# Prefetches spread over the tiles, one store for a tile's maxima, and the division moved from GpSimd to VectorE

## The chip, the cores and the metric

The kernel runs as one program on the 8 cores of one Trainium2 chip. Four cores (0, 2, 4, 6) have the role LOW, four (1, 3, 5, 7) the role HIGH; the four HIGH cores finish their part after some 585 us, so the time is set by the LOW cores. The metric is the device time of the slowest core in microseconds, median over runs. PE is TensorE (matmul), PEld its weight load, DVE is VectorE, ACT is ScalarE, POOL is GpSimd, SP is SyncE, whose queue issues most transfers.

## The reference, cut to what matters

```python
def _lofi(x, Wl_q, Wl_kv, Wl_proj, bl_proj):          # the LOW role: 6 heads of 32
    q = (x @ Wl_q)                                     # 9216 queries for each head
    xp = x.reshape(Bx, H // 2, 2, W // 2, 2, C).mean(axis=(2, 4))
    k, v = xp @ Wl_kv                                  # 2304 keys for each head
    attn = jax.nn.softmax(einsum('bhnd,bhmd->bhnm', q, k) * SCALE, axis=-1)
    out = einsum('bhnm,bhmd->bhnd', attn, v)
    return out @ Wl_proj + bl_proj
...
x = x + _L0_conv_ref(_gn(x), ...)                      # window attention (HIGH) and the above (LOW)
x = x + _L1_conv_ref(_gn(x), L1_conv_offset)           # shift by an offset, 5x5 depthwise kernel
```

Everything is float32 of shape (2, 384, 96, 96). A LOW core computes six heads of attention of 9216 queries against 2304 keys, the output projection of its 96 channels, adds its part of x (x_mine) and the bias, and then the second layer.

## The kernel before, in words

**Tiles.** In the attention stage a LOW core works through 36 tiles t = 0 to 35 (six heads by six chunks of 1536 queries). A tile has 18 blocks of 128 keys, taken two by two as nine pairs 0 to 8. A block has three score units of 512 queries.

**The maxima.** The softmax needs a maximum for each query before the scores are computed. TensorE therefore computes scores for the next tile a first time, as 27 "maxima units" (`max_unit`, L1587) that VectorE reduces from PSUM (`read_unit`, L1884), three units in each pair. After the 27th unit of a tile VectorE makes the maxima into two float16 parts (`split_max`, L1890 to L1900, into `max_split`). SP stores them (`move_max`, L1453: four transfers, one for each strip of 32 partitions) into `maxima` in DRAM, waits until they have landed, and loads them back as two rows behind the queries of the next tile (L1458, into `q_ring`). The first score matmul of tile t (`scores`, L1602) waits for that load (`m_in`). So the scores come out with the maximum subtracted and ScalarE takes their exponential (L1730).

**The lead.** The loop in which units are issued runs 3 units ahead at first. `EXTRA_AT` names three pairs, counted from tile 0, in which six units are issued and not three (a doubled pair); after them the maxima of tile t + 1 are complete at the end of pair 4 of tile t. The values (3, 12, 21) are pair 3 of tiles 0, 1 and 2.

**Two buffers of maxima.** Units go in turn to two places of two PSUM banks. TensorE can fill a place only when VectorE has read the unit before the last one; this couples the two engines closely.

**The sums.** TensorE multiplies the exponentials with v (`weigh`, L1613). The softmax's denominators are made beside it: a transfer of POOL's queue adds the odd block of a pair to the even one (`join`, L1801, 768 KB each, eight a tile), POOL adds the result to `prob_sum` (`add`, L1820, eight a tile), and TensorE folds the sum over the partitions once a tile in pair 5 (`fold`, L1622). For tile t - 1 this is finished during tile t: ScalarE copies the sum out, VectorE transposes it (`turn`, L1856, after the reads of pair 6), inverts it (`invert`, L1860), ScalarE spreads it (L1759), VectorE transposes back (`turn_back`, L1869, after the reads of pair 7), and POOL multiplies the tile's output by it (`divide`, L1828, 128x384, into `o_norm`). SP stores `o_norm` (`save_o`, L1463).

**What is loaded for later.** Before tile 0 SP's queue issues what the projection and the second layer need far later: `load_x` (12 pieces of x_mine, 12 pieces of the bias, the taps, the constants of the second layer) and `load_w_last`. They stand between the load of the maxima of tile 0 and everything that SP does for tile 1.

Each engine follows an order written out by hand; semaphores tie them together.

## Time and profile before

| what | value |
|---|---|
| median of 3 runs | 1629.35 us (1625.33 to 1638.12) |
| the profiled execution, its own time | 1627.15 us |
| its span on the slowest core, core 6 | 1625.4 us |
| spans of the other LOW cores 0, 2, 4 | 1618.1, 1615.3, 1618.1 us |
| PE busy | 1494.7 us, 92% |
| DVE busy | 1375.2 us, 85% |
| POOL busy | 1336.3 us, 82% |
| ACT busy | 1214.6 us, 75% |
| attention stage on core 6 | 202.4 to 1555.8 us |

The span counts from the first to the last instruction of a core; the time of the execution is 1.8 us longer than the longest span. In the attention stage PE's row of forty slices reads 9 nearly everywhere, so a tile's length is read first from PE, and the other engines by what they make PE wait for.

### The profile page before, as it was taken

What the parts mean: (1) busy time and instruction counts of PE and PEld (TensorE: products, weight loads), DVE (VectorE), ACT (ScalarE), POOL (GpSimd) and SP (SyncE); (2) the same over time, 40 slices, a digit from 0 to 9 for tenths busy, and PEclk for the clock granted to TensorE, in tenths of its full rate; (3) what the DMA queues carried; (4) which work ended last, traced back from release to release, by engine and by line L of the source; (5) the groups of instructions that cost most, each with busy time, mean ns of one, the idle gap of its engine ahead of it and who ended that gap; (6) DMA issues with size and microseconds to landing.
All of it is one profiled execution on the core that took longest, in us unless ns stands there. A gap on an engine that the chain in (4) does not pass through costs nothing.

```text
span 1625.4 us, 53401 instructions; the slowest of 8 cores (582.7 to 1625.4 us)
## 1 busy us (share of the span) xinstructions
PE 1494.7 (92%) x23546; PEld 798.9 (49%) x23546; DVE 1375.2 (85%) x1492; ACT 1214.6 (75%) x2214; POOL 1336.3 (82%) x654
## 2 busy tenths in 40 slices
PE   0278796999999999999999999999999999999998
PEld 0144342455544454666555665444555454554338
DVE  7868795899998998989999998998999998999153
ACT  2378374788887888888888887887888888887734
POOL 3166245899999999999999999999999999999800
PEclk9999898999999999999999999999999999999999
DMA  9857496789999989899999998999999989899865
GB/s 289 270 178 228 108 218 134 162 175 191 191 187 198 189 179 189 181 205 186 191 189 190 185 202 183 187 189 184 208 185 191 191 181 189 181 189 206 197 164 153
DMA packets 119745, 308.60 MB, mean 190 GB/s; under 512 B 63474, under 2 KB 71506, under 8 KB 118194
## 3 DMA queue, kind: packets, MB, share of 16 engines
q0 software_dynamic: 40320, 220.22, 68.3%
q1 hardware_dynamic: 76250, 83.03, 18.1%
q8 instruction: 186, 3.05, 0.7%
q10 hardware_dynamic: 2936, 1.87, 0.4%
q14 instruction: 53, 0.43, 0.1%
HBM read 57.47 MB, written 25.49 MB: 51 GB/s over the span
## 4 chain that ended last, share of the span: by engine, by line
PE 40%; POOL 22%; DMA 16%; SPq 5%; issue 2%; DVE 2%; ACT 0%; POOLq 0%; DVEq 0%
POOL prob_sum L1820 21%; PE banks L1602 12%; PE banks L1613 12%; PE banks L1587 11%; DMA probs<-probs 10%; DMA maxima<-max_split 4%; DMA q_ring<-maxima 3%; SPq L1453 2%; PE banks L1622 2%; PE banks L1654 2%; POOL probs L1801 1%; DVE part_max L1884 1%; PE banks L1054 1%; SPq L1472 1%; PE banks L1065 1%
## 5 line engine op out<-in xcount | busy, mean ns | idle before, releaser
L1884 DVE TENSOR_REDUCE part_max<-banks 128x1 f32<-128x1024 f32 x945 | 1117.9, 1217 | 115.5 <-PE banks L1587 108.2
L1730 ACT ACTIVATE probs<-banks 128x512 f32<-128x512 f32 x1944 | 1045.9, 598 | 218.2 <-PE banks L1602 216.5
L1820 POOL TENSOR_TENSOR prob_sum<-prob_sum,probs 128x1536 f32<-128x1536 f32 x245 | 946.1, 3862 | 13.6 <-DMA probs<-probs 7.4
L1602 PE MATMUL banks<-q_ring,k_ring 98*32 98x512 f16 x7776 | 671.0, 381 | 23.5 <-DMA q_ring<-maxima 22.9
L1587 PE MATMUL banks<-k_ring,q_ring 96*32 96x512 f16 (+1 forms) x8400 | 594.6, 359 | 12.3 <-PEq L1994 6.3
L1613 PE MATMUL banks<-probs,v_ring 128*32 128x384 f32 x5184 | 545.1, 487 | 0.0
L1602 PEld LDWEIGHTS banks<-q_ring,k_ring 98*32 98x32 f16 x7776 | 242.0, 96 | 311.4 <-issue 116.2
L1587 PEld LDWEIGHTS banks<-k_ring,q_ring 96*32 96x32 f16 x8400 | 257.5, 97 | 218.5 <-issue 62.0
L1801 POOL DMA_DIRECT2D probs<-probs x280 | 308.4, 1139 | 56.7 <-PE banks L1613 53.5
L1613 PEld LDWEIGHTS banks<-probs,v_ring 128*32 128x32 f32 x5184 | 181.7, 111 | 101.1 <-issue 2.0
L1820 POOL TENSOR_TENSOR prob_sum<-probs 128x1536 f32<-128x1536 f32 x35 | 122.8, 3508 | 22.6 <-issue 22.3
L1828 POOL TENSOR_TENSOR o_norm<-out_sb,recip 128x384 f32<-128x384 f32 x36 | 54.8, 1523 | 21.9 <-DVE recip L1869 21.9
L866 POOL TENSOR_TENSOR pool<-lxn 128x384 f32<-128x384 f32 x15 | 23.4, 1557 | 54.7 <-DVE pl L892 54.7
L264 PE MATMUL g_ps<-mean_sq,to_g 128*32 128x2 f32 x6 | 0.5, 191 | 60.5 <-DVE mean_sq L219 60.5
L1745 ACT ACTIVATE sum_sb<-banks 128x384 f32<-128x384 f32 x34 | 16.7, 491 | 45.4 <-PE banks L1622 45.4
L866 POOL TENSOR_TENSOR pool<-pool,lxn 128x384 f32<-128x384 f32 x30 | 42.5, 1418 | 2.4
L1622 PE MATMUL banks<-probs,ones 128*32 128x384 f32 x424 | 44.3, 485 | 0.0
L760 PE MATMUL lring_ps<-lxh,wh 128*128 128x512 f16 (+2 forms) x126 | 33.2, 357 | 9.5 <-ACT lxh L825 6.4
L1856 DVE STREAM_TRANSPOSE sum_t<-sum_sb 128x384 f32<-128x384 f32 x36 | 20.5, 569 | 24.3 <-ACT sum_sb L1754 23.9
L211 DVE BATCH_NORM_STATS2 gn_stats<-pieces 128x6 f32<-128x512 f32 x54 | 32.8, 678 | 9.7 <-DMA pieces<-x 9.7
L887 DVE TENSOR_TENSOR lxl<-lxn,lxh 128x1536 f16<-128x1536 f32 x18 | 36.2, 2019 | 0.5 <-ACT lxh L825 0.5
L817 ACT ACTIVATE lxn<-x_ring,shift,mean_rstd 128x768 f32<-128x768 f32 x30 | 31.1, 1091 | 6.5 <-DMA x_ring<-x 6.5
(151 smaller groups left out, 745.6 us busy)
## 6 DMA issues: line engine op xcount, KB each, us to landing
probs<-probs POOLq DMA_DIRECT2D x280, 768.0 KB, 7.9
x_ring<-x SPq DMA_DIRECT2D x18, 768.0 KB, 8.3
pieces<-x SPq DMA_DIRECT2D x8, 1536.0 KB, 24.0
q_ring<-q_parts SPq DMA_DIRECT2D x96, 96.0 KB, 6.2
attention_out<-o_norm SPq DMA_DIRECT2D x34, 192.0 KB
q_parts<-q_main SPq DMA_DIRECT2D x12, 384.0 KB, 4.4
probs<-attention_out SPq DMA_DIRECT2D x7, 576.0 KB, 8.4
xb<-x_mine SPq DMA_DIRECT2D x12, 288.0 KB, 6.7
```

The lines of the kernel that those rows point to most:

```text
L760: last = nc.tensor.matmul(ring_ps[row:row + rows, bank, 0:width], (wh, wl)[a][:, ct, col + first:col + first + rows], src[b][:, ct, at:at ...
L866: nc.gpsimd.tensor_tensor(pool4[:, ct, :], first, view[:, i], ALU.add).then_inc(summed, 1)
L887: nc.vector.tensor_tensor(xl[:, s % 2, ct, :], xn[:, ct, :], xh[:, s % 2, ct, :], ALU.subtract).then_inc(xl_done, 1)
L1587: last = nc.tensor.matmul(max_ps[strip * D:(strip + 1) * D, b, to:to + n], q_ring[0:3 * D, t % SLOTS, col:col + D], k_ring[0:3 * D, t // C ...
L1602: last = nc.tensor.matmul(score_ps[strip * D:(strip + 1) * D, n % SCORE_BANKS, :], k_ring[0:3 * D + 2, t // CHUNKS % 2, col:col + D], q_ri ...
L1613: last = nc.tensor.matmul(out_ps[quarter * D:(quarter + 1) * D, 0:QUARTER], v_ring[:, t // CHUNKS % 2, kb * D:(kb + 1) * D], quarter_of(t, ...
L1622: ins = nc.tensor.matmul(to[quarter * D:(quarter + 1) * D, :], ones[:, :], quarter_of(t, part, quarter), start=first, stop=last)
L1730: nc.scalar.activation(slot(t, u // PER_KB)[:, at:at + BANK], score_ps[:, n % SCORE_BANKS, :], ACT.Exp, scale=SCALE).then_inc(drained, 1)
L1801: pool.dma_start(slot(t, 2 * pair), slot(t, 2 * pair + 1), accum_op=ALU.add).then_inc(paired[turn % 3], 16)
L1820: nc.gpsimd.tensor_tensor(whole, first, slot(t, 2 * pair), ALU.add).then_inc(adds_done, 1)
L1828: nc.gpsimd.tensor_tensor(o_norm[:, t % 2, :], out_sb[:, t % 2, :], recip[:, :], ALU.mult)\
L1884: nc.vector.tensor_reduce(out, src, AX.X, ALU.max).then_inc(last_read if ends_tile(g) else max_read, 1)
```

## The change: what it does

Five things are changed together in the LOW role.

1. A tile's maxima are stored by one transfer of 128 partitions (before four of 12 partitions), so `maxima` in DRAM has another layout, and they are loaded back by two transfers, one for each of the two rows (before one for both).
2. Of the 12 pieces of x three are loaded before tile 0, and one behind each of the tiles 1 to 9. The bias follows at tile 12, the taps and constants at tile 13, `w_last` at tile 14. ScalarE adds the bias from tile 15 on, and not from tile 2.
3. The doubled pairs are 2, 5 and 12: pairs 2 and 5 of tile 0 and pair 3 of tile 1.
4. The division is an instruction of VectorE, directly behind `turn_back`, and no longer one of POOL.
5. The maxima of tile 0 are stored by SP alone, by the same single transfer; two of the four stood in ScalarE's queue.

```diff
-            for i in strips:
-                engine.dma_start(m_dram[0, :, :, i, :], max_split[32 * i:32 * i + QB, :, :]).then_inc(m_saved, 16)
+            sp.dma_start(m_dram[0], max_split[:, :, :]).then_inc(m_saved, 16)
...
-    EXTRA_AT = (3, 12, 21)
+    EXTRA_AT = (2, 5, 12)
...
-    BIAS_AFTER, BIAS_TILE = 20, 2
+    BIAS_AFTER, BIAS_TILE = 20, 15
+    X_AT_ONCE = 3
     TURN_AT, BACK_AT = 6, 7
-    DIVIDE_PAIR = 6
...
                 if t > 0:
                     sp.wait_ge(m_ready, t)
-                    for i in range(4):
-                        sp.dma_start(m_dram[t, :, :, i, :], max_split[32 * i:32 * i + QB, :, :]).then_inc(m_saved, 16)
-                sp.wait_ge(m_saved, 64 * (t + 1))
+                    sp.dma_start(m_dram[t], max_split[:, :, :]).then_inc(m_saved, 16)
+                sp.wait_ge(m_saved, 16 * (t + 1))
                 if t > 0:
 
-                    sp.wait_ge(m_in, 16 * t)
-                sp.dma_start(q_ring[3 * D:3 * D + 2, t % SLOTS, :].rearrange("s (c i r) -> s c i r", i=4, r=32), m_dram[t].rearrange("c s i r -> s c i r")).then_inc(m_in, 16)
+                    sp.wait_ge(m_in, 32 * t)
+                for part in range(2):
+                    rows_of = m_dram[t].rearrange("(i c) s r -> s c i r", c=32)[part, 0:QB]
+                    sp.dma_start(q_ring[3 * D + part:3 * D + part + 1, t % SLOTS, :].rearrange("s (c i r) -> s c i r", i=4, r=32), rows_of.unsqueeze(0)).then_inc(m_in, 16)
...
-                load_x()
-                load_w_last()
+                for n in range(X_AT_ONCE):
+                    load_x(n)
                 for t in range(TILES):
...
+                    if 0 < t <= STRIPS * GROUPS - X_AT_ONCE:
+                        load_x(X_AT_ONCE + t - 1)
+                    if t == BIAS_TILE - 3:
+                        load_bias()
+                    if t == BIAS_TILE - 2:
+                        load_taps()
+                    if t == BIAS_TILE - 1:
+                        load_w_last()
...
-                        if pair == DIVIDE_PAIR and t > 0:
-                            divide(t - 1)
-                divide(TILES - 1)
...
+            def divide(t):
+
+                dve.wait_ge(inv_step, INV * (t + 1))
+                dve.wait_ge(out_moved, t + 1)
+                if t > 1:
+                    dve.wait_ge(o_saved[t % 2], saves_through(t - 2))
+                nc.vector.tensor_tensor(o_norm[:, t % 2, :], out_sb[:, t % 2, :], recip[:, :], ALU.mult)\
+                  .then_inc(*((o_ready, 1) if t < LATE_FROM else (last_ready[t % 2], LAST_READY)))
...
                             if pair == BACK_AT:
                                 turn_back(t - 1)
-                for step in (turn, invert, turn_back):
+                                divide(t - 1)
+                for step in (turn, invert, turn_back, divide):
                     step(TILES - 1)
```

On SP's queue, from the load of the maxima of tile 0 (L1458) to tile 2, this stands in the kernel before:

```order
 L1458 DMA q_ring<-maxima 2x12x128
 L1469 DMA xb<-x_mine 32x24x96 x12
 L1472 DMA bias<-b_out 32x1 x12
 L1473 DMA taps<-taps_stored 96x2304
 L1012 DMA to_g<-to_groups_mine 32x3x8 x4
 L1013 DMA eye_sb<-identity 8x8
 L1480 DMA w_last<-w_out 32x3x32 x4
 L1453 DMA maxima<-max_split 24x1x32 x4
 L1458 DMA q_ring<-maxima 2x12x128
 L1437 DMA q_ring<-q_parts 32x1536 x3
```

and this in the changed kernel (its lines are numbered a little lower):

```order
 L1454 DMA q_ring<-maxima 1x48x32 x2
 L1464 DMA xb<-x_mine 32x24x96 x3
 L1447 DMA maxima<-max_split 128x64
 L1454 DMA q_ring<-maxima 1x48x32 x2
 L1432 DMA q_ring<-q_parts 32x1536 x3
 L1440 DMA k_ring<-k_parts 32x2304 x3
 L1441 DMA v_ring<-v_rows 128x576
 L1447 DMA maxima<-max_split 128x64
 L1454 DMA q_ring<-maxima 1x48x32 x2
 L1459 DMA attention_out<-o_norm 4x32x384
 L1464 DMA xb<-x_mine 32x24x96
```

Of the 34 transfers ahead of the maxima of tile 1, three are left.

On VectorE, in a steady tile from the turning of the sums on, this stands before:

```order
 L1856 STREAM_TRANSPOSE sum_t<-sum_sb 128x384
 L1860 RECIPROCAL sum_t<-sum_t 128x12
 L1884 TENSOR_REDUCE part_max<-banks 128x1 x3
 L1869 STREAM_TRANSPOSE recip<-recip_t 128x384
 L1884 TENSOR_REDUCE part_max<-banks 128x1 x2
```

and this in the changed kernel:

```order
 L1858 RECIPROCAL sum_t<-sum_t 128x12
 L1891 TENSOR_REDUCE part_max<-banks 128x1 x2
 L1891 TENSOR_REDUCE part_max<-banks 128x4
 L1867 STREAM_TRANSPOSE recip<-recip_t 128x384
 L1875 TENSOR_TENSOR o_norm<-out_sb,recip 128x384
 L1891 TENSOR_REDUCE part_max<-banks 128x1 x8
```

The division stands between the transpose back and the three reads of pair 8.

## Rows read from the trace of the kernel before

**Rows 1.** Stretches: length, busy PE, PEld, DVE, ACT, POOL (x), clock, DMA share, GB/s.
```profile
339.23:1483.24 1144.01, 1134.13 (x19100) 613.60 (x19093) 1048.69 (x1055) 944.02 (x1785) 1105.76 (x528) 1.00 0.92 189
560.80:597.21 36.41, 36.41 (x616) 18.49 (x620) 33.59 (x35) 30.43 (x59) 34.72 (x18) 1.00 0.91 185
```

**Rows 2.** Stretches, same columns: tile 7 and tile 34.
```profile
485.49:524.15 38.66, 36.83 (x620) 18.70 (x612) 34.52 (x35) 30.96 (x59) 37.34 (x18) 1.00 0.98 204
1483.24:1518.01 34.77, 32.99 (x512) 13.62 (x513) 20.12 (x22) 29.29 (x57) 32.05 (x16) 1.00 0.98 207
```

**Rows 3.** SP's queue by time: start, us, what; its last prefetch issue.
```profile
237.98 5.21 SPq L1480 DMA_DIRECT2D w_last<-w_out  x4
```

**Rows 4.** DVE's last maxima step and PE's first score of tile 1.
```profile
234.98 0.19 DVE L1900 SCALAR_TENSOR_TENSOR max_split<-banks,max_split 128x32 f16<-128x32 f32 x1
...
255.38 0.62 PE L1602 MATMUL banks<-q_ring,k_ring 98*32 98x512 f16 x4 [13.26 <-DMA q_ring<-maxima]
```

**Rows 5.** Stretches of core 6 at half clock, columns as in the first group.
```profile
255.38:259.70 4.32, 4.32 (x40) 1.53 (x44) 2.31 (x2) 1.68 (x3) 0.00 (x0) 0.50 0.68 184
314.30:317.70 3.40, 3.40 (x36) 1.24 (x28) 1.84 (x2) 1.09 (x2) 2.43 (x1) 0.50 1.00 202
```

**Rows 6.** Core 4: its wait at tile 1, then two of its stretches.
```profile
PE banks L1602 <- DMA q_ring<-maxima: 5.6, 1, 5.6
...
247.51:254.00 6.49, 6.49 (x68) 2.78 (x72) 2.73 (x3) 2.77 (x5) 5.86 (x2) 0.50 1.02 224
330.80:1476.04 1145.24, 1134.41 (x19100) 636.02 (x19092) 1048.71 (x1055) 943.87 (x1785) 1106.08 (x528) 1.00 0.92 189
```

**Rows 7.** DVE in tile 0: the doubled pair and the pair behind it.
```profile
215.44 6.95 DVE L1884 TENSOR_REDUCE part_max<-banks 128x1 f32<-128x1024 f32 x6 [0.29 <-PE banks L1587]
222.69 3.61 DVE L1884 TENSOR_REDUCE part_max<-banks 128x1 f32<-128x1024 f32 x3 [0.29 <-PE banks L1587]
```

**Rows 8.** The chain of waits from tile 8's maxima to its first score.
```profile
506.49 0.20 DVE max_split L1900
...
510.97 6.60 DMA maxima<-max_split
...
517.58 6.53 DMA q_ring<-maxima
```

**Rows 9.** DVE behind the reads of pair 7 of tile 28, by time.
```profile
1294.70 0.57 DVE L1869 STREAM_TRANSPOSE recip<-recip_t 128x384 f32<-128x384 f32 x1
1295.19 3.45 DVE L1884 TENSOR_REDUCE part_max<-banks 128x1 f32<-128x1024 f32 x3
```

**Rows 10.** The third maxima unit of pair 7, then of pair 8, tile 28.
```profile
1292.58 0.36 PEld L1587 LDWEIGHTS banks<-k_ring,q_ring 96*32 96x32 f16 x12 [0.18 <-DVE part_max L1884]
...
1292.71 0.62 PE L1587 MATMUL banks<-k_ring,q_ring 96*32 96x256 f16 x16
...
1296.62 0.61 PE L1587 MATMUL banks<-k_ring,q_ring 96*32 96x512 f16 x8
```

**Rows 11.** A group of lines: busy us, mean ns | idle before.
```profile
L880 DVE TENSOR_TENSOR pool<-pool,lxn 128x384 f32<-128x384 f32 x6 | 3.3, 558 | 0.2
```

**Rows 12.** DVE with two SBUF operands, and a POOL addition beside it, projections.
```profile
84.38 1.75 DVE L887 TENSOR_TENSOR lxl<-lxn,lxh 128x1536 f16<-128x1536 f32 x1
...
87.58 2.12 DVE L887 TENSOR_TENSOR lxl<-lxn,lxh 128x1536 f16<-128x1536 f32 x1
...
84.62 2.37 POOL L866 TENSOR_TENSOR pool<-lxn 128x384 f32<-128x384 f32 x1 [32.88 <-DVE pl L892]
```

**Rows 13.** Transpose back and POOL's addition beside it, tiles 16 and 7.
```profile
852.71 0.57 DVE L1869 STREAM_TRANSPOSE recip<-recip_t 128x384 f32<-128x384 f32 x1
...
849.85 3.62 POOL L1820 TENSOR_TENSOR prob_sum<-prob_sum,probs 128x1536 f32<-128x1536 f32 x1
...
519.18 0.57 DVE L1869 STREAM_TRANSPOSE recip<-recip_t 128x384 f32<-128x384 f32 x1
...
516.99 4.09 POOL L1820 TENSOR_TENSOR prob_sum<-prob_sum,probs 128x1536 f32<-128x1536 f32 x1
```

More of the change, by code:

```diff
@@ L713, in sync @@
                         save_kv(s)
-                save_maxima(sp, (0, 1))
+                save_maxima(sp)
                 sp.wait_ge(q0_in, 48 * FIRST)
@@ L847, in scalar @@
                         move(s, n)
-        def last_scalar(act):
-            with act.If(roles["scalar"] == LOW):
-                save_maxima(act, (2, 3))
         def gpsimd(pool):
@@ L1463, in save_o, with load_x, load_bias @@
                 sp.dma_start(head_rows(t), o_norm[:, t % 2, :]).then_inc(o_saved[t % 2], 16)
-            def load_x():
-                for j in range(GROUPS):
-                    for strip in range(STRIPS):
-                        own = xb[strip * D:(strip + 1) * D, j, :, :].rearrange("p c (r x) -> p (c r) x", x=IMW)
-                        sp.dma_start(own, rows(x_mine, j, strip)).then_inc(x_in, 16)
+            def load_x(n):
+                j, strip = n // STRIPS, n % STRIPS
+                own = xb[strip * D:(strip + 1) * D, j, :, :].rearrange("p c (r x) -> p (c r) x", x=IMW)
+                sp.dma_start(own, rows(x_mine, j, strip)).then_inc(x_in, 16)
+            def load_bias():
                 for strip in range(STRIPS):
@@ L1472, in load_x, with load_taps @@
                         sp.dma_start(bias[strip * D:(strip + 1) * D, j:j + 1], b_out[j * D:(j + 1) * D, :]).then_inc(x_in, 16)
+            def load_taps():
                 sp.dma_start(taps[:, :, :, :], taps_dram).then_inc(taps_in, 16)
@@ L1491, in _ @@
             with sp.If(roles["sync"] == HIGH):
-                load_x()
+                for n in range(STRIPS * GROUPS):
+                    load_x(n)
+                load_bias()
+                load_taps()
                 load_w_last()
@@ L1507, in _ @@
                 move_max(0)
-                load_x()
-                load_w_last()
+                for n in range(X_AT_ONCE):
+                    load_x(n)
                 for t in range(TILES):
@@ L1519, in _ @@
                         save_o(t - 1)
+                    if 0 < t <= STRIPS * GROUPS - X_AT_ONCE:
+                        load_x(X_AT_ONCE + t - 1)
+                    if t == BIAS_TILE - 3:
+                        load_bias()
+                    if t == BIAS_TILE - 2:
+                        load_taps()
+                    if t == BIAS_TILE - 1:
+                        load_w_last()
                     if t == TILES - 4:
@@ L1593, in scores @@
                 if u == 0:
-                    pe.wait_ge(m_in, 16 * (t + 1))
+                    pe.wait_ge(m_in, 32 * (t + 1))
                 if n >= SCORE_BANKS:
@@ L1820, in add @@
                 nc.gpsimd.tensor_tensor(whole, first, slot(t, 2 * pair), ALU.add).then_inc(adds_done, 1)
-            def divide(t):
-                pool.wait_ge(inv_step, INV * (t + 1))
-                pool.wait_ge(out_moved, t + 1)
-                if t > 1:
-                    pool.wait_ge(o_saved[t % 2], saves_through(t - 2))
-                nc.gpsimd.tensor_tensor(o_norm[:, t % 2, :], out_sb[:, t % 2, :], recip[:, :], ALU.mult)\
-                  .then_inc(*((o_ready, 1) if t < LATE_FROM else (last_ready[t % 2], LAST_READY)))
             with pool.If(roles["gpsimd"] == LOW):
@@ L1895, in split_max @@
                 if t > 0:
-                    dve.wait_ge(m_saved, 64 * t)
+                    dve.wait_ge(m_saved, 16 * t)
                 nc.vector.tensor_scalar(max_split[:, 0, :], max_rows[:, :], -1.0 / STEP, None, ALU.mult).then_inc(dve_step, 1)
@@ L1976, in displaced_attention_kernel @@
     v_dram = scratch("v_rows", [H, 128, KEYS // 128 * D], f32)
-    m_dram = scratch("maxima", [H * PIX // 1536, 1536 // 128, 2, 4, 32], f16)
+    m_dram = scratch("maxima", [H * PIX // 1536, 128, 2, 32], f16)
     att_dram = scratch("attention_out", [H * D, PIX], f32)
@@ L2017, in _ @@
                 window.scalar(act)
-                low_last_scalar(act)
             @block.gpsimd
```

8 lines of the change are left out of this document (4 added, 4 removed).

## The prediction, made before the changed kernel ran

> **What bounds the kernel now.** I read the spans first, then PE tile by tile, then what PE waits for, then the engines tied to it. Core 6 is the slowest with 1625.4 us, the next LOW cores take 1618.1; the profiled execution took 1627.15 us, 1.8 more than its span and 2.2 less than the median of the runs (1629.35). The sum below is made against 1627.15.
>
> The tiles 3 to 33 take 1144.0 us, 36.90 each; a tile in which PE waits for nothing takes 36.41, with PE busy for all of it [rows 1]. PE is the bound, and what can be won in these 31 tiles is 0.49 us each. They wait at the first score, for the maxima. The chain ahead of tile 8 shows the wait: DVE ends the split at 506.69, SP has issued four stores by 510.97, the last lands after 6.60 us, the load takes 6.53, and the score starts at 524.1 [rows 8]. That is 17.4 us, and PE idles for 1.83 us of tile 7 [rows 2], so some 15.6 us were there from the split to the tile's end. The larger loss is ahead of tile 1: the maxima are ready at 235.17, but SP works through its prefetches until 243.19 [rows 3], and PE stands still for 13.26 us before 255.38 [rows 4].
>
> **What the change removes.**
>
> (a) The wait at tile 1. PE came to it at 242.12 (255.38 less 13.26). In the changed kernel PE comes later, at 245.5, by a second doubled pair in tile 0 (b); the maxima are ready at about 234.6 (one pair earlier, 3.9 us, with 3.35 us more for the doubling). One store, bounded by the 6.6 us of rows 8, and a load of at most 6.5, both with an issue of about half a microsecond, end at 248.7 at worst. With the queues as empty as the three pieces of x leave them I expect some 8 us, so no wait: -13.3 us. The half clock that follows on PE's standstill goes too: 4.32 us at 0.50 cost 2.2 us [rows 5]. A second such stretch, 3.40 us in tile 2, cost 1.7; I take it as a consequence of the same disturbed start, and count -1.7.
>
> (b) The doubled pairs. Six reads occupy DVE for 7.25 us from group to group, three 3.90 (the pitch of the pairs): a doubled pair costs 3.35 us [rows 7]. Three before, three after; one moves from tile 2 to tile 0: 0.
>
> (c) The waits of the tiles 3 to 33. One store in place of four removes three issues, by rows 8 about 4.3 us from the split to the last issue against one of 0.8 to 1.4, so some 3 us. The chain of 17.4 becomes about 14.4, under 15.6. 1144.0 - 31 x 36.41 = 15.3 us go, and in tile 34, where PE is busy 32.99 of 34.77, another 1.8 [rows 2]. The bounds are 0 (the landings grow by what the issue saves: a store over 128 partitions, two loads of small pieces for one) and 17.1. I take all of it, as 3 us is more than tile 7's 1.83.
>
> (d) The prefetches in tiles 1 to 14: on SP each of these transfers costs about 1.3 us to issue (5.21 / 4) [rows 3], behind the load of the maxima, the store of the output and ahead of the next queries, for which nothing waits before the next tile's end. The bytes are the same. 0, and up to 5 us if the pieces hold up POOL's transfers. The bias on ScalarE moves by 13 tiles: 0; ScalarE is busy 944 of 1144 us. The store of tile 0's maxima by one queue: 0, as its load waits for the stage to open.
>
> (e) The division leaves POOL: 0. POOL is nearly full (1105.8 of 1144.0), but PE is busy through all of tile 9 with POOL as it is [rows 1]; the room that POOL gains hides nothing.
>
> The gains: 13.3 + 2.2 + 1.7 + 15.3 + 1.8 = **34.3 us**.
>
> **What the change adds: the division on DVE.** DVE is busy 33.6 of 36.41 us [rows 1], which seems to leave room. But TensorE may fill a place only when the unit before the last has been read, so what counts is DVE's lateness at one point. After the transpose back (1294.70 to 1295.27) the reads of pair 8 begin at 1295.19; the first, of 1.2 us, ends at 1296.39, and the third unit of pair 8 starts on PE at 1296.62, on its beat [rows 9, 10]. In pair 7 the same unit shows what lies between the end of a read and a matmul: the weight load, idle for 0.18 us on DVE, starts at 1292.58 and the matmul at 1292.71. So a read must end some 0.15 us before 1296.62: DVE has only **0.08 us** to spare.
>
> The division has two operands of 128x384 in SBUF: 0.56 us alone, 0.49 from start to start, as the transpose and the reads behind it follow each other [rows 9, 11]. It needs the transpose's result, 0.04 us more. And it has to share: DVE's two-operand instruction of 1536 elements takes 1.75 us where it comes first (84.38) and 2.12 where POOL is already adding (87.58), and a POOL addition that started at 84.62 behind the first lasted 2.37 us, until 0.86 us after DVE's had ended [rows 12]. Each waits for the other to end. The Trainium skill (SBUF — State Buffer, "Who interferes with whom") states it as an exclusive lock between a VectorE instruction with two SBUF inputs and a GpSimd instruction that reads SBUF; the trace agrees, 2.12 for 1.75 us, and without that rule the sum would be that of rival B below.
>
> How long DVE waits depends on what is left of POOL's addition when the transpose ends. In tile 16, where POOL keeps up, the transpose ends at 853.28 and the addition at 853.47: 0.15 after the dependency. In tile 7, where POOL is late, 519.75 against 521.08: 1.3 [rows 13]. Relieved of the division POOL should keep up with the transfers that PE releases, so I take 0.25, near tile 16, and keep 0 and 0.6 as ends.
>
> PE's loss per tile: 0.49 + 0.04 + 0.25 - 0.08 = 0.70 us. The division of tile t - 1 stands before pair 8 of tile t, and there are reads behind it in the tiles 1 to 33: 33 x 0.70 = **+23.1 us**. In tiles 34 and 35 nothing is read, and the last division (0.56 us) has PE's projections beside it: 0.
>
> **The sum**: 1627.15 - 34.3 + 23.1 = **1616 us**. The other cores: core 4 stood 5.6 us at tile 1 and lost 3.2 us to half clock, its tiles 3 to 33 are 16.5 us over 31 x 36.41 [rows 6], 1.8 in tile 34; 1618.1 + 1.8 - 27.1 + 23.1 = 1615.9. So no other core takes over, and what made core 6 the slowest is gone.
>
> **The rivals.**
>
> A. The division costs PE nothing, because DVE's reads catch up before PE needs them. For it: DVE is idle for 2.8 us of tile 9. Against it: the 0.08 us of rows 10. 1627.15 - 34.3 = 1593 us. Chance 0.12.
>
> B. POOL and DVE do not get in each other's way: 0.45 per tile, 14.9 us, 1608 us. Rows 12 speak against it; for it, that POOL may simply have ended its addition by then. Chance 0.12.
>
> C. The change does not shorten the chain of the maxima. The new load is spread over other transfer engines than a load of two rows; the landing is that of the slowest, and stores landed later (6.60) than loads may have to. The Trainium skill (DMA: Bandwidth & Descriptors, "Why a DMA increments its semaphore by 16 and not by 1") says that a transfer uses the largest number of engines up to 16 that divides its outermost dimension, and is complete with the last of them. With half of the 15.3 us left, the time is 1624. Chance 0.12.
>
> D. The slower side: POOL's additions shift so that the division arrives early in one. An addition lasts 3.5 us and DVE waits for half of it, 1.75: 33 x (0.49 + 0.04 + 1.75 - 0.08) = 72.6 us, 1665 us. It decides from a wait of about 1.15 us on, where 33 x 1.60 puts the time 1% above the median; tile 7 had 1.3. Chance 0.07.
>
> E. My forecast: the waits go, the division costs 0.5 to 1.05 us a tile: 1609 to 1627. Chance 0.57.
>
> **The numbers.** The range reaches from 1602 (B, and a start that gains a little more on all cores) to 1629 (E's upper end and C with 2 us on top); A and D lie outside, 0.19 together. About 1% is what a measurement of this kernel can tell from no change; below 1613 is faster. That holds A, B and of E the part with a lock wait under 0.16 us, 0.19: 0.43 in all. D is slower, 0.07. The rest is 0.50. The predicted time, 1616, is E's.
>
> **What would show it.** (a): no wait over 1 us at the first score of tile 1, which starts by 246 us, and no half clock behind it. (c): the waits of L1602 for the load of the maxima add up to under 2 us. The division: DVE's instruction writing `o_norm` takes 0.6 to 1.2 us in steady tiles (0.56 at the end), PE's stretch from tile to tile is 37.1 us, and once per tile a weight load of a maxima unit in pair 8 is late on DVE's reads by over half a microsecond. POOL idles 1 us or more per tile. The prediction fails if the division takes over 1.5 us, or if tiles run at 36.4.

## The result: 2.6% slower, by early transfers and a lock together

The changed kernel takes 1671.03 us (median of 4 runs, 1668.87 to 1780.36), the kernel before 1627.34 beside it. The ratio is **1.0262**, 95% interval 1.0223 to 1.0301; 1616 us and no slower than 1629 were forecast. The profiled execution took 1668.87 us; its slowest core is core 0 with a span of 1667.0, the other LOW cores lie at 1661.4 to 1663.5, so nothing rests on one odd core. In some executions of any kernel here the cores show a lower granted clock and the time is some per cent longer (1780.36 us is one); a ratio compares executions without that, each kernel against the kernel before run beside it on the same chip.

The page of the changed kernel: engines, the chain that ended last (its shares of the span; below it the chain of the kernel before), then groups (busy us, mean ns | idle before, releaser).

```profile
PE 1505.9 (90%) x23546; PEld 757.8 (45%) x23546; DVE 1416.3 (85%) x1528; ACT 1219.0 (73%) x2214; POOL 1299.0 (78%) x618
...
DMA 39%; POOL 31%; PE 12%; issue 3%; DVE 2%; ACT 1%; SPq 0%; POOLq 0%; DVEq 0%; ACTq 0%
...
PE 40%; POOL 22%; DMA 16%; SPq 5%; issue 2%; DVE 2%; ACT 0%; POOLq 0%; DVEq 0%
...
L1830 POOL TENSOR_TENSOR prob_sum<-prob_sum,probs 128x1536 f32<-128x1536 f32 x245 | 917.2, 3744 | 107.9 <-DMA probs<-probs 104.7
...
L1875 DVE TENSOR_TENSOR o_norm<-out_sb,recip 128x384 f32<-128x384 f32 x36 | 40.7, 1132 | 1.3
```

The chain ran mostly through PE before, with GpSimd and transfers in it already; now GpSimd's additions and the transfers that join `probs` for them make up most of it, and PE's share has fallen from 40% to 12%. GpSimd, freed of the division, waits 104.7 us for those joins. The division takes 1132 ns in the mean, where 560 is its length alone [rows 11]. What is waited for, changed kernel, core 0 (us in all, times, longest):

```profile
POOL prob_sum L1830 <- DMA probs<-probs: 104.7, 70, 4.7
PE banks L1597 <- DVE part_max L1891: 33.9, 43, 1.9
```

The same view gives 20.9 us over 17 waits of PE's fold for GpSimd (1.5 us before), and 5.0 us for the maxima, of which 3.47 at tile 1 (22.9 before, 13.26 at tile 1 [rows 4]). So most of the waits that were to go went, and larger ones came. Of the 41.6 us between the two slowest cores (1667.0 and 1625.4), PE's waits for VectorE are 28.9 (5.0 before), its fold's waits for GpSimd 19.4, its longer busy time 11.2, and its waits for the maxima -17.9. Two stretches of steady tiles, columns as in [rows 1]: tiles 3 to 14, then 15 to 33.

```profile
333.52:805.38 471.86, 444.91 (x7396) 218.07 (x7392) 421.70 (x421) 364.11 (x685) 415.14 (x193) 0.99 0.92 185
805.38:1523.39 718.01, 698.01 (x11708) 351.84 (x11704) 663.02 (x666) 583.88 (x1102) 658.23 (x305) 1.00 0.92 185
```

A tile takes 39.3 us while the prefetches are spread over the tiles, and 37.8 behind them, against 36.9 [rows 1].

**One tile, changed kernel.** SP, GpSimd, VectorE and PE by time (start, us), then the chain; tile 27's first score is at 1257.94.

```profile
1255.48 0.55 SPq L1459 DMA_DIRECT2D attention_out<-o_norm  x1
1257.56 3.27 SPq L1432 DMA_DIRECT2D q_ring<-q_parts  x3
...
1251.27 3.75 POOL L1830 TENSOR_TENSOR prob_sum<-prob_sum,probs 128x1536 f32<-128x1536 f32 x1
...
1270.71 3.48 POOL L1830 TENSOR_TENSOR prob_sum<-prob_sum,probs 128x1536 f32<-128x1536 f32 x1 [2.60 <-DMA probs<-probs]
...
1253.90 1.55 DVE L1875 TENSOR_TENSOR o_norm<-out_sb,recip 128x384 f32<-128x384 f32 x1
...
1256.64 0.61 PE L1597 MATMUL banks<-k_ring,q_ring 96*32 96x512 f16 x8 [1.24 <-DVE part_max L1891]
```

```profile
1258.71 11.92 DMA probs<-probs
```

The division starts at 1253.90, 2.63 us into an addition of GpSimd that lasts until 1255.02, and ends at 1255.45, 0.43 us behind it: most of its time is waiting. PE idles 1.24 us behind it. SP stores `o_norm` at once, at 1255.48, 2.5 us ahead of the tile's end, and issues three loads of the next queries from 1257.56 to 1260.83. The first join that GpSimd issues in tile 27, at 1258.71, behind the store and among those loads, lands after 11.92 us, and GpSimd's third addition in the tile waits 2.60 us for it. GpSimd's later additions start late too, and so one of them is again under way when the next division comes.

### The profile page after: what moved, and what is told of

It is laid out like the page before. It is cut to its first block, busy times and chain, and to the rows that moved or that the text cites. A ratio compares the mean times of both kernels' runs of the same rounds, so it can differ in the third digit from the quotient of the medians.

```text
span 1667.0 us, 53328 instructions; the slowest of 8 cores (585.0 to 1667.0 us)
## 1 busy us (share of the span) xinstructions
PE 1505.9 (90%) x23546; PEld 757.8 (45%) x23546; DVE 1416.3 (85%) x1528; ACT 1219.0 (73%) x2214; POOL 1299.0 (78%) x618
## 4 chain that ended last, share of the span: by engine, by line
DMA 39%; POOL 31%; PE 12%; issue 3%; DVE 2%; ACT 1%; SPq 0%; POOLq 0%; DVEq 0%; ACTq 0%
DMA probs<-probs 38%; POOL prob_sum L1830 30%; PE banks L1612 3%; PE banks L1623 2%; PE banks L1597 2%; DVE part_max L1891 2%; PE banks L1664 1%; PE banks L1632 1%; PE banks L1049 1%; POOL probs L1811 1%; PE banks L1060 1%; ACT probs L1740 1%; DMA maxima<-max_split 0%; DMA q_ring<-maxima 0%; PE banks L1670 0%
## 5 line engine op out<-in xcount | busy, mean ns | idle before, releaser
L1830 POOL TENSOR_TENSOR prob_sum<-prob_sum,probs 128x1536 f32<-128x1536 f32 x245 | 917.2, 3744 | 107.9 <-DMA probs<-probs 104.7
L1597 PEld LDWEIGHTS banks<-k_ring,q_ring 96*32 96x32 f16 x8400 | 241.1, 97 | 276.2 <-DVE part_max L1891 74.5
L1612 PEld LDWEIGHTS banks<-q_ring,k_ring 98*32 98x32 f16 x7776 | 229.2, 96 | 302.2 <-issue 114.3
L1811 POOL DMA_DIRECT2D probs<-probs x280 | 287.6, 1083 | 53.0 <-PE banks L1623 48.9
L1623 PEld LDWEIGHTS banks<-probs,v_ring 128*32 128x32 f32 x5184 | 171.5, 110 | 111.9 <-issue 2.5
L1830 POOL TENSOR_TENSOR prob_sum<-probs 128x1536 f32<-128x1536 f32 x35 | 129.0, 3687 | 10.1 <-issue 10.1
L1632 PE MATMUL banks<-prob_sum,ones 128*32 128x384 f32 x280 | 30.4, 503 | 21.0 <-POOL prob_sum L1830 20.9
L1875 DVE TENSOR_TENSOR o_norm<-out_sb,recip 128x384 f32<-128x384 f32 x36 | 40.7, 1132 | 1.3
## 6 DMA issues: line engine op xcount, KB each, us to landing
xb<-x_mine SPq DMA_DIRECT2D x12, 288.0 KB, 12.3
```

Source lines behind the costliest of these rows:

```text
L1597: last = nc.tensor.matmul(max_ps[strip * D:(strip + 1) * D, b, to:to + n], q_ring[0:3 * D, t % SLOTS, col:col + D], k_ring[0:3 * D, t // C ...
L1612: last = nc.tensor.matmul(score_ps[strip * D:(strip + 1) * D, n % SCORE_BANKS, :], k_ring[0:3 * D + 2, t // CHUNKS % 2, col:col + D], q_ri ...
L1623: last = nc.tensor.matmul(out_ps[quarter * D:(quarter + 1) * D, 0:QUARTER], v_ring[:, t // CHUNKS % 2, kb * D:(kb + 1) * D], quarter_of(t, ...
L1632: ins = nc.tensor.matmul(to[quarter * D:(quarter + 1) * D, :], ones[:, :], quarter_of(t, part, quarter), start=first, stop=last)
L1811: pool.dma_start(slot(t, 2 * pair), slot(t, 2 * pair + 1), accum_op=ALU.add).then_inc(paired[turn % 3], 16)
L1830: nc.gpsimd.tensor_tensor(whole, first, slot(t, 2 * pair), ALU.add).then_inc(adds_done, 1)
```

## The experiments

### The parts, each by itself

**Division back on GpSimd**, the rest as changed:

```diff
-                                divide(t - 1)          # VectorE, behind turn_back
+                        if pair == DIVIDE_PAIR and t > 0:
+                            divide(t - 1)              # GpSimd
```

> The changed kernel with the division back on POOL behind its addition of pair 6, all else as changed. Theory 1 (the division on VectorE is what costs: PE waits 34 us for its reads in the changed kernel, 5 us before, and the later tiles make POOL's sums late too): 1600 to 1618 us, PE's waits for VectorE's reads back at 5 us. Theory 2 (the transfers spread over tiles 1 to 14 stretch POOL's transfers): 1640 to 1660 us, tiles 3 to 12 stay near 39 us. Theory 3 (the one store and two small loads disturb the transfers in every tile): above 1640 us, with POOL still waiting some 100 us for its transfers.

1634.9 us, ratio 1.0034 (1.0009 to 1.0059). The division, in the company of the rest, is nearly the whole loss. The fold's waits are gone and GpSimd waits 4.2 us for joins; PE waits 28.8 us for the maxima. The time lies above the 1600 to 1618 us that theory 1 asked for, and those waits are part of what keeps it there.

**Division on VectorE alone**, the rest as before (the reverse edit):

> The kernel before with one edit: the division is VectorE's, behind the transpose back. Theory 1: 1650 to 1670 us, division instructions of 0.6 to 2.2 us, PE waiting some 30 us more for VectorE's reads. Theories 2 and 3: within 10 us of the kernel before.

Ratio 1.0327 (1.0281 to 1.0373), more than the whole change. Its waits, core 4:

```profile
POOL prob_sum L1820 <- DMA probs<-probs: 95.7, 64, 4.3
PE banks L1587 <- DVE part_max L1881: 38.3, 43, 4.1
PE banks L1622 <- POOL prob_sum L1820: 10.3, 13, 2.6
```

**One store and two loads alone:**

```diff
-                    for i in range(4):
-                        sp.dma_start(m_dram[t, :, :, i, :], max_split[32 * i:32 * i + QB, :, :])
+                    sp.dma_start(m_dram[t], max_split[:, :, :])
-                sp.dma_start(q_ring[3 * D:3 * D + 2, ...], m_dram[t].rearrange("c s i r -> s c i r"))
+                for part in range(2):
+                    sp.dma_start(q_ring[3 * D + part:3 * D + part + 1, ...], rows_of.unsqueeze(0))
```

> The kernel before with one edit: a tile's maxima stored by one transfer and loaded by two. The forecast's term: the waits for the maxima at the tiles' first scores go, 15 to 20 us, 1607 to 1615 us. Theory 3: slower than before or equal, 1625 to 1645 us, since the landings of POOL's transfers grow.

Ratio 1.0105 (1.0085 to 1.0125): slower, where a gain of 15 us was forecast. The chain from the end of the split to tile 8's first score, core 2 (start, us, what):

```profile
509.81 8.84 DMA maxima<-max_split
...
518.66 0.76 SPq L1454
...
519.46 6.70 DMA q_ring<-maxima
```

From the store's issue at 509.81 to the last load's landing 16.35 us pass. The one store takes 8.84 us to land and not 6.60 [rows 8], but three issues are saved, and the store side as a whole gains: over tiles 4 to 33 of core 2 the load is issued 8.6 us behind the split in the mean, against 10.3 on core 2 of the kernel before. The loads lose more than that. The second queues 0.8 us behind the first, and in the tiles where PE waits, 7.6 us pass from the first load's issue to the first score, against 5.4 before. PE's waits for the maxima are 35.4 us on core 2, where the kernel before has 13.7 on core 2 and 22.9 on core 6; 11.8 of them are at tile 1.

**Spread prefetches alone** (`load_x` one piece per tile, constants in tiles 12 to 14):

> The kernel before with one edit: three pieces of x before tile 0, the others and the constants spread over tiles 1 to 14. The forecast's term: the wait at tile 1 goes, 5 to 15 us faster, 1612 to 1622 us. Theory 2: the tiles 1 to 12 grow by 1 us or more each, 1630 to 1645 us.

Ratio 1.0026 (1.0001 to 1.0051). On core 6 SP has no prefetch in its way: split at 237.36, four stores from 237.38, load at 246.54, score at 252.28. PE still stood for 7.98 us of 13.26 [rows 4]. On the other LOW cores it stood longer than before, 7.8 to 8.2 us against 5.4 to 5.9.

**Doubled pairs alone**, `EXTRA_AT` from (3, 12, 21) to (2, 5, 12):

> The kernel before with only the doubled maxima products moved from pairs 3, 12, 21 of the list of tile 0's groups to 2, 5, 12. The changed kernel with the division on GpSimd had 1.0034, the single store alone 1.0105 and the spread alone 1.0026: the sum of those two is 1.013, so the moved products, or the parts together, have to give some 0.010 back. Theory 'the products bring it: they end earlier, so the maxima of tile 1 or of each tile are ready earlier and hide the slower loads': with only them 0.99 to 1.000 (1612 to 1627) and the last maxima of a tile more than 16.2 us before the next tile's start. Rival (the prediction's step b) 'nothing': 1624 to 1631, the maxima ready 15.7 us before the start as before, and the parts simply do not add up.

Ratio 0.9936 (0.9893 to 0.9979): probably a gain, against the prediction's 0. The traces, one execution each and from different chips, show where, and that it is not on every core (us, worked out from the first scores' times):

```
                                core 0   core 2   core 4   core 6
tiles 0 to 2: before            129.3    129.6    129.4    136.9
  doubled pairs moved           130.3    122.9    131.9    127.3
PE's wait at tile 1: before       5.4      5.9      5.6     13.3
  spread prefetches alone         8.1      8.2      7.8      8.0
  one store, two loads alone     12.8     11.8     13.6     16.8
  doubled pairs moved             3.6      0        3.5      0
  changed kernel                  3.5      3.7      1.7      0
```

On core 2 tile 2 loses the pair and 2.5 us (39.74 to 37.27); tile 0 takes it in (32 more matmuls in the records) and does not grow (46.45 to 44.93), since PE idled 7.8 us of it; and the wait at tile 1 goes, as PE comes later to the same maxima. A pair moved from a full tile to one with room need not be 0. Of the change's parts it is the doubled pairs, and not the prefetches, that shorten the wait at tile 1.

### Is it the lock, the length, or the transfers?

**A VectorE operation with one SBUF operand** in the division's place, GpSimd without division (the output is the undivided sum):

```diff
-                nc.vector.tensor_tensor(o_norm[:, t % 2, :], out_sb[:, t % 2, :], recip[:, :], ALU.mult)
+                nc.vector.transpose(o_norm[:, t % 2, :], out_sb[:, t % 2, :])
```

> The kernel before, POOL's division taken out, and at the place where the changed kernel has VectorE's division a VectorE transpose of out_sb into o_norm, which reads one operand of SBUF instead of two (the output is the undivided sum, so the result is not the attention). With the division itself at that place the time was 1.0327 of before, fast runs 1667 to 1686, and one division took 1.22 us with its wait. Theory 'it is the lock between VectorE and GpSimd (an operation of VectorE with two SBUF operands waits for the addition that GpSimd is in)': the transpose takes 0.5 to 0.6 us flat, VectorE loses some 0.6 us per tile instead of 1.3, so 33 x 0.6 = +20 us or less: 1636 to 1652 (1646). Theory 'it is the length of any added instruction and what is moved with it (stores and loads of SyncE come earlier)': 1655 to 1680. Theory 'the steps of VectorE before it are what costs': no difference from the division, 1667 to 1686.

Two of its four runs can be compared, 1644.96 and 1648.17 us, against a median near 1626 beside them: some 1.2%, too few for an interval. It lasts 578 ns each time, and still GpSimd waits 84.0 us for joins and the fold 11.0 for GpSimd. So a loss remains where the VectorE instruction waits for nothing.

**GpSimd's division cut to 8 of 384 columns**, nothing added on VectorE (the output is then not the attention):

> The kernel before, with GpSimd's division cut from 384 columns to 8 (o_norm is set to 0 once, so the output is not the attention), nothing put on VectorE. GpSimd gets about 1 us per tile. Theory 'GpSimd was off the path, its relief is worth nothing' (the prediction's step e): 1624 to 1631, and what GpSimd gains it waits for the joins of probs (7.4 us in all before, now 15 to 50 us). Theory 'the relief helps PE's fold, which waited 1.5 us in all': no more than 2 us. Rival 'the relief harms, because attention_out's stores and the loads behind them on SyncE start earlier and slow the joins down, so that the fold waits for the addition': 1632 to 1642 with 5 to 12 us of waits of the fold.

1612.96 us, 0.9911 (0.9882 to 0.9940). GpSimd's relief is worth 15 us, not nothing: from 1523 to 793 ns per division. PE is busy 1132.17 of 1134.80 us in tiles 3 to 33 of core 2, and waits 8.8 us for the maxima, 5.5 of them at tile 1. So most of the waits of tiles 3 to 33 (7.8 us at first scores on core 6 before, 2.3 here) go with GpSimd's division alone, SP's four issues left as they are. Why they go is not shown in full; the load of the maxima is issued 9.6 us behind the split in place of 10.3.

**VectorE's division, the store held back.** In the kernel before with VectorE's division, one wait more on SP puts the store of `o_norm`, and the loads of q, K and V queued behind it, back from 3 us before a tile's end to just behind its start:

```diff
                 sp.wait_ge(o_ready, t + 1)
+                if t + 2 < TILES:
+                    sp.wait_ge(filled, unit_turn(t + 2, 2) + 1)
                 sp.dma_start(head_rows(t), o_norm[:, t % 2, :])
```

> The kernel before with the division on VectorE (as in the run of 1.0327), and SyncE holding the store of o_norm back until PE has filled the third bank of the tile after the next, which is where that store started before (2.8 us into a tile; with VectorE's division 3 us before its end). The loads of q, K and V behind it on SyncE go back to their old time with it. Theory 'part of the loss is transfers of SyncE that start earlier and slow the joins of probs': waits of PE's fold for GpSimd fall from 10.3 us to under 4, and the time to 1.022 to 1.028 of before (1664 to 1674). Theory 'all of the loss is VectorE': ratio 1.030 to 1.036, and the fold's waits stay near 10 us.

**Ratio 1.0020** (0.9981 to 1.0058) in place of 1.0327. It went further than the theory behind it, which asked for 1.022 to 1.028. What is waited for, core 4, to be read against the three lines of the division alone:

```profile
PE banks L1589 <- DVE part_max L1883: 19.5, 43, 4.1
POOL prob_sum L1822 <- DMA probs<-probs: 17.1, 18, 3.0
```

PE's fold waits 0.7 us for GpSimd. One tile of it, core 4; tile 19 starts at 933.19:

```profile
934.53 0.57 SPq L1465 DMA_DIRECT2D attention_out<-o_norm  x1
935.20 2.67 SPq L1437 DMA_DIRECT2D q_ring<-q_parts  x3
...
926.15 4.11 POOL L1822 TENSOR_TENSOR prob_sum<-prob_sum,probs 128x1536 f32<-128x1536 f32 x1
...
933.97 1.45 POOL L1803 DMA_DIRECT2D probs<-probs  x1
...
943.95 3.47 POOL L1822 TENSOR_TENSOR prob_sum<-prob_sum,probs 128x1536 f32<-128x1536 f32 x1 [0.57 <-DMA probs<-probs]
...
930.11 0.58 DVE L1867 TENSOR_TENSOR o_norm<-out_sb,recip 128x384 f32<-128x384 f32 x1
```

The join at 933.97 goes out ahead of the store, and the third addition waits for it for 0.57 us. The addition beside the division starts 29.8 us into its tile, in the changed kernel's tile above 31.2; it ends at 930.26 and the division at 930.69, so the two hardly meet. In the mean of 32 divisions it is 0.64 us (1.22 with the transfers early). Means over tiles 4 to 31, worked out from the instructions' times (us after the tile's first score):

```
                                      before   division   division,     store early,  changed
                                               alone      store late    loads late
store of o_norm issued (median)         2.8     35.4 (*)     1.3          35.0 (*)     35.5 (*)
tile's first join: issue to landing     8.9     11.5         9.3          11.2         11.6
third addition: wait for its join       0.02     2.22        0.23          1.97         2.44
seventh addition starts                30.7     31.3        29.9          30.9         31.6
(*) in the tile before, some 2.5 to 3 us ahead of the tile's end
cores 6, 4, 4, 2 and 0; in the fourth kernel the third addition waits 1.6 to 2.0 us on the four cores
```

With the store late VectorE's division comes 33.8 us into a tile, and an addition lasts some 3.8: starting at 29.9 it is over by then. With the transfers early the division comes at 34.2 (changed kernel 34.6), and an addition that starts at 31.3 (31.6) is not over. With the transpose in the division's place and the transfers early the tile's first join lands after 11.0 us, and the second and third addition wait 2.1 us together: the join is served late with no lock in play.

**Store early, loads late** (the same wait behind the store instead of ahead of it):

> The kernel before with the division on VectorE; SyncE stores o_norm at once, 3 us before a tile's end, but then waits until PE has filled the third bank of the next tile before it issues the loads of q, K and V. With store and loads early the ratio was 1.0327, with both late 1.0020. Theory 'the loads are the harm (96 KB x 3 in each tile, 720 KB of K and V in five of them, just ahead of the tile's joins)': 1.000 to 1.008. Theory 'the store of 192 KB is the harm': 1.02 to 1.033. Both by halves: 1.010 to 1.020.

Ratio 1.0189 (1.0161 to 1.0217), near the upper end of "both by halves". Holding only the loads gives back 1.4 of the 3.3 per cent, holding the store as well another 1.7. With the store of 192 KB alone ahead of the join the third addition already waits 1.97 us of 2.22 on this core (1.6 to 2.0 on the four).

**The fourth corner: one-operand operation, store late** (its output is not the attention):

> The kernel before with a VectorE transpose (one SBUF operand) in the division's place, so that the output is not the attention, and store and loads of SyncE late. The other three corners: division early 1.0327, division late 1.0020, transpose early 1645 and 1648 us against 1626 in the runs of before beside it (about 1.012). Theory 'the lock costs only where the transfers have moved GpSimd's additions onto the division; what is left with the transfers late is the division's own length, the same for a transpose': 0.998 to 1.003, within 3 us of the division late, less some 4 us for the one division of 4.4 us in tile 1. Rival 'the lock costs something in each tile': 0.985 to 0.995, as the run with GpSimd's division cut to 8 columns (0.9911).

Ratio 0.9995 (0.9975 to 1.0015). The square:

```
                               store early      store late
two SBUF operands (division)      1.0327          1.0020
one operand (transpose)           about 1.012     0.9995
```

With the transfers late the lock costs 0.25%, with them early 2.1%. The early transfers cost 1.2% without the lock, 3.1% with it. Neither cause alone makes the whole loss. (The corner "about 1.012" rests on two runs.)

**The changed kernel with the store held back:**

> The changed kernel, all parts of it, with one wait more: SyncE holds the store of o_norm until PE has filled the third bank of the tile after the next. In the kernel with the division on VectorE alone this took the ratio from 1.0327 to 1.0020. The changed kernel's is 1.0262, the changed kernel with the division on GpSimd 1.0034. Theory 'the changed kernel is slow because the store of o_norm and the loads behind it on SyncE start some 5 us earlier in a tile, which delays the joins, the additions of GpSimd with them, and sets these beside VectorE's divisions (lock)': 1.002 to 1.009, 1631 to 1643 (1635), a division 0.6 to 0.7 us in the mean, GpSimd's waits for joins under 30 us. Rival 'the prefetches of x and the single store of the maxima collide with the joins in their own way, with or without that wait': 1.012 to 1.026, with waits for joins over 50 us.

None of its five executions (1684.41 us and more) can enter a ratio, so its time decides nothing. On core 4 of the fastest (span 1629.1 us, granted clock 0.986) GpSimd waited 10.8 us for joins and PE 17.7 for VectorE. The same kernel once more:

> The changed kernel with the store of o_norm on SyncE held until PE has filled the third bank of the tile after the next, once more, since the run before met no undisturbed execution (its least disturbed core took 1629.1 us, with tiles 3 to 33 at 37.4 us). Theory 'early transfers are the cause of the loss': 1.000 to 1.008 (the same with one load of the maxima had 1.0012), 1628 to 1640. Rival 'another part collides by itself': 1.012 to 1.026.

1627.54 us, **ratio 1.0007** (0.9983 to 1.0030), against 1.0262 without that one wait. The cause found in parts holds for the whole.

### What could beat both

**One store, and the old single load.** The store's 128 partitions go into a layout of 32 keys, of which the load takes 12 as before:

```diff
-                    for i in range(4):
-                        sp.dma_start(m_dram[t, :, :, i, :], max_split[32 * i:32 * i + QB, :, :])
+                    sp.dma_start(m_dram[t].rearrange("c s i r -> i c s r"), max_split[:, :, :])
...
-                ... m_dram[t].rearrange("c s i r -> s c i r")
+                ... m_dram[t, 0:QB].rearrange("c s i r -> s c i r")
```

> The kernel before, with the maxima of a tile stored by one transfer of 128 partitions, but into a layout of 32 (not 12) keys x 2 parts x 4 strips x 32, out of which the load is still the single transfer of 12 keys of before (24 pieces of 256 bytes). The run with one store and two loads took 1643.0 us (ratio 1.0105): its store ran 8.3 us from issue to landing where before from the first of four stores to the load was 10.6 us, and its two loads took 8.4 us where the single load took 6.5. Theory 'the two loads are the cost': store 8.3 + load 6.5 = 14.8 us of chain against 17.1 of before, the waits of PE for the maxima fall from 22.9 us to some 10 to 18, time 1612 to 1626 (1620). Theory 'one store lands late by itself' (it crosses 128 pieces of 128 bytes, 80 of them padding): the time stays at 1638 to 1645. Waits and time of before again, 1627 +-4, would mean that the store's gain and its lateness cancel.

1619.13 us, 0.9939 (0.9905 to 0.9974), where two loads had 1.0105. So the two loads made the single store a loss (the second issue and the pieces of 64 bytes were not told apart, and the store's layout in DRAM differs as well). PE waits 9.2 us for the maxima.

**The same in the changed kernel, store held back:**

> The run before this one (changed kernel with the late store of o_norm), and the maxima still by one store but read back by one load of 24 pieces of 256 bytes instead of two loads of 48 pieces of 64. Alone that layout had a ratio of 0.9939 against 1.0105 with two loads. Theory 'the second load costs by itself': waits of PE for the maxima under 10 us and 5 to 15 us faster than the run before this one: 1620 to 1632 (1625). Rival 'with the waits for maxima covered by later tiles, the layout does not matter here': within 3 us of the run before this one.

1.0012 (0.9985 to 1.0040), no different from 1.0007 with two loads. The maxima are no longer waited for in steady tiles there, and the layout matters no more.

**One load, VectorE's division, store late:**

> A candidate for faster than both: the kernel before with one store and one load of the maxima (ratio 0.9939 alone), the division on VectorE and the late store of o_norm (ratio 1.0020 alone); no spread of prefetches, doubled maxima where they were. If the two act one beside the other: 0.992 to 0.998, 1615 to 1625. If PE's waits for the maxima were also what the late store removed (0.2 us of gaps there against 8 to 10 before), the layout brings nothing here: 1.000 to 1.004, 1628 to 1635, which I hold for the likelier.

1.0037 (1.0001 to 1.0073), as held likely: with VectorE's division in it, the layout brings nothing.

**One load and the doubled pairs moved**, division on GpSimd:

> A candidate for faster than both: the kernel before with one store and one load of the maxima (alone 0.9939) and the doubled products at 2, 5, 12 (alone 0.9936); division on GpSimd, no spread prefetches. If they add: 0.985 to 0.990 (1604 to 1612). If both only shorten the wait of PE for the maxima of tile 1 (8 to 13 us before) and cannot do it twice: 0.992 to 0.995 (1615 to 1620). The first moved the waits of tiles 3 to 33, the second tile 1's (3.5 us and none against 5 to 13), so I hold 0.988 for likely.

1616.3 us, **0.9932** (0.9915 to 0.9950), faster than both kernels, but hardly faster than one of the two edits alone, and not the 0.988 that was held likely. PE does not wait at tile 1 there at all, and tiles 0 to 2 take 122 us on all four cores (126 to 130 with one load alone); tiles 3 to 33 still take 36.75 to 36.86 us each.

## Why the prediction was wrong, step by step

- **The division, lock wait of 0.25 us.** This term failed. The mechanism was named (and rival D, 1665 us, had its sign and its place), but its size was read from tiles 16 and 7 [rows 13], that is from GpSimd's timing before the change, with the argument that GpSimd without the division would keep up with PE. It keeps up with its transfers, and these came later: 0.64 us of wait per division in the changed kernel (1.20 less 0.56), just past the 0.6 kept as an end. (In the kernel before with VectorE's division and the store held back the whole instruction takes 0.64, so the wait is 0.08.) 33 x (0.49 + 0.04 + 0.64 - 0.08) would be 36 us, and the sum 1629. The Trainium skill (SBUF — State Buffer, "Who interferes with whom") states the lock between a VectorE instruction with two SBUF inputs and a GpSimd instruction that reads SBUF, and says that one with at most one SBUF input, outside the two-port modes, does not contend. The traces agree: 578 ns for each transpose in that place, up to 4439 for a division that started 0.01 us behind an addition of 4.03 us.
- **The division's length, 0.45 us per tile.** With the store late PE's waits for VectorE rise from 5.0 to 19.5 us; less the 4.1 of that single division 10.4, or 0.33 per tile. About right; and it costs nothing net, since the waits for the maxima in tiles 3 to 33 go from 7.8 us on core 6 to none (tiles of 36.95 us against 36.90). With GpSimd's division cut to 8 columns and none on VectorE a tile takes 36.6: what GpSimd's relief gives, VectorE's added instruction takes.
- **What the sum left out altogether: the transfers that hang on the division.** An earlier result releases its store earlier, and SP's loads behind it. Step (d) counted SP's issues, step (e) GpSimd's time, and none asked what 480 KB issued ahead of a join, instead of behind it, do to the join. That was worth 1.2% alone and made the lock's 2.1% possible. This is the step that decided the sign: with the lock's wait put right the sum is 1629, about the time before, and the measured 1671.03 is 42 us above it.
- **(c), the maxima: 15.3 us.** Failed in sign when alone (1.0105): the store side saved 1.6 us of the 3 forecast, and two loads in place of one cost more. The term was also too large from the start: it counted all that a tile takes over 36.41 us as waiting for the maxima, where PE was idle for 1144.01 - 1134.13 = 9.9 us [rows 1], 7.8 of it at the first scores. It was assumed that landings stay as they are; the bound "the landings grow by what the issue saves" was kept, "by more" was not. Rival C was the right one, and too mild. In the changed kernel PE waits 5.0 us for them, but because PE is late for other reasons.
- **(a), tile 1: 13.3 us.** Half right: 3.47 us of wait are left on core 0, the first score is at 249.20 instead of 246, and the granted clock is 0.50 from there to 253.00, so the half clock did not go either. SP's prefetches explained less than they seemed to: without them core 6 still waited 7.98, and the other cores longer than with them. And tiles 0 to 2 of core 0 take 131.9 us, against 129.3 of the same core before: a wait of 13 us was core 6's alone, and core 0, the slowest of the changed kernel, had 5.4 of it to lose.
- **(b), doubled pairs: 0.** Probably wrong: 0.9936 alone (up to 0.9979), by the wait at tile 1.
- **(d), spread: 0 to 5 us.** Held alone, 1.0026. In the changed kernel the tiles with spread prefetches take 1.5 us more than those behind, and the pieces of x land after 12.3 us in the median (6.7 before). With the store late the whole is at 1.0007, so this seems in part a cost of the same collision; on core 4 of the changed kernel's first run with the store held back the difference is still 0.8 us (granted clock 0.98 in these tiles, 1.00 behind them).
- **(e), GpSimd's relief: 0.** Wrong: 0.9911 when VectorE doesn't pay for it. That PE was busy through all of tile 9 showed a good tile, and not the others; and the chain of the kernel before, with POOL at 22% and DMA at 16% of the span, already said that GpSimd was partly on the path.
- The parts do not add: 3.3 + 1.05 + 0.3 - 0.6 per cent are 4.0, and the change has 2.6. A PE that is late for GpSimd hides the maxima's chain: the split ends 17.1 us ahead of the next tile there, not 15.7.
- **The signs named.** The division takes 1.20 us in the mean, at the end of its 0.6 to 1.2; the waits for the maxima are 5.0 and not under 2; a tile takes 38.4 and not 37.1. So the signs fail at the tile's length, and the division's time alone would not have told.

Not shown is why exactly the join is served late: that it stands behind what was issued ahead of it is read from the order and its landing (8.9 us in the mean before, 11.6 in the changed kernel), not from each packet. That a larger gap between store and join would bring back GpSimd's 0.9% beside VectorE's division was not tried; the transpose with the store late, at 0.9995, speaks against it.

## What to carry to other kernels

When an operation is moved to an engine that finishes it earlier, list what its result releases, transfers above all, and look at what these now stand ahead of. If the old time was right, hold the transfer back with a wait on a count of the bounding engine: here one such line was worth 2.6%, and what it saved is the change's loss, not time of the kernel before. A wait for a lock is set by the two engines' phases, so it can't be read from the trace of before once the change moves either of them; and a term that is measured on the slowest core must be asked of the next one too.

## Of the hardware

- A VectorE instruction with two SBUF operands that started with an addition of GpSimd lasted nearly as long as that addition and itself: 4439 ns beside 4.03 us, where 560 is its own.
- A single store of 128 partitions took 8.84 us to land where the last of four stores of 12 partitions took 6.60 [rows 8]. How long it takes hangs on the moment: from the split to the load's issue 8.6 us pass in the mean of tiles 4 to 33 where it and the two loads are the only edit (10.3 with four stores), and 5.7 in the changed kernel.
- Two loads in pieces of 64 bytes in place of one in pieces of 256: 1.7% of this kernel's time (1.0105 against 0.9939), for 6 KB per tile.
- A store of 192 KB issued some 2.5 to 3 us ahead of a tile's end, on another queue, and the loads behind it: the 768 KB transfer that GpSimd issues next lands 11.5 us behind its issue in the mean, against 8.9 to 9.3 where it goes out ahead of the store.
